# A linear attention and expert block: the products with the chunk states set together ahead of the numerators, chunk states by quarters, three tiles brought by TensorE, a new order of the work

## The chip, the cores and the metric

The kernel runs on one core of one Trainium2 chip. The metric is the device time of one execution in microseconds, lower is better.

## The reference, cut to what matters

```python
x = x + attention(layernorm(x))       # x: 4 batches x 512 tokens x 128
x = x + experts(layernorm(x))
# attention: 16 heads of 8, causal, linear; q, k = relu(.) + 1e-6
kv    = cumsum(k^T v over tokens);  k_cum = cumsum(k)
out   = (q . kv) / max(q . k_cum, 1e-6);  out @ out_w.T + out_b
# experts: softmax of 8 router logits, the best 2 of 8 experts,
# y = gelu(x @ w1[e].T) @ w2[e].T  (128 -> 512 -> 128), weighed and added
```

## The kernel before, in words

Everything is float32. The five engines each run one list of steps that is written out by hand (by a planner), and semaphores tie them. The attention works batch by batch (b = 0 to 3), each batch in four tiles of 128 tokens and eight chunks of 64 tokens.

For a batch: `front_transpose` and `xnT` give the normalised tokens transposed; `front_k`, `front_q`, `front_v` are the projections; ScalarE adds the epsilon to the keys (`keys_eps`), VectorE spreads the queries into `q_exp` by head of a group (`expand_q`, four instructions of 512 columns, line 1076). `score` (lines 717, 724) makes the products of keys and queries within a chunk, for a pair of tiles; ScalarE's `score_out` (528) writes them back in one instruction. `chunk_states` (694) gives sums of k^T v: seven states per batch (the first chunk needs none), as four half tiles of 64 tokens and three whole tiles; the output of a state is 64 columns wide in the PSUM bank. VectorE's `states_even` and `states_odd` (1108, 1110, 1100) add the halves and put each into a 128x128 matrix that is zero outside the heads. `numerator(b, t)` has two parts: the product of the queries of its two chunks with the states before them (741, a stationary of 128 columns, 64 moving columns), and then, when the scores are there, 32 small products with the values (747). `den_sum` (755), `den_max`, `den_reciprocal` and `replicate_rden` (766) give the divisor, `back_divide` (1135) divides, `back_out` (774) projects, `back_x2` adds the residual that GpSimd's `residual_bias` (405) prepared.

Then the router: `back_statistics`, `back_scale` on GpSimd (398), `back_shift`, `back_norm` on ScalarE (541), `back_transpose` (781), `back_logits` (787), `route` in 18 small steps on VectorE (1161 to 1203; step 11 writes `chosen`, 1185), `back_rank` and `count_rows` on TensorE (796 to 814). `sort` on GpSimd sends each batch's rows to their expert by eight indirect DMAs (424). `table` (1228 to 1290) turns counts into the first row and the weights of each of 39 tiles of 128 rows, in three parts: tiles 0 to 8 after batches 0 and 1, 9 to 16 after batch 2, the others after batch 3.

The tile loop: SyncE loads a tile's rows, `rows_in` (825) transposes, `rows_out` (565) copies, `first_weights` (1307) copies a quarter-megabyte slice of w1 to a fixed place, `up` (834), `hidden` (571, gelu), `down` (849), `weigh` (1323, 1325). GpSimd sends a tile's result to its tokens by an indirect DMA (`send`, 439), and SyncE fetches the sums' parts per batch (`results_in`, 364). The last `DIRECT` tiles aren't sent: TensorE adds them to the last batch's tokens by a product with a matrix of zeros and ones (`bring`, 860, built by `find_tokens`). `finish` (1470) and a last addition (1486) end it. A float32 product is two passes, so a matmul counts as two instructions in the profile.

Of the kernel before, what the change touches and what calls it, by code (L numbers as in the profile page):

```python
# [17 lines left out]
P = 128  # L18
# [8 lines left out]
HEADS, HD = 16, 8  # L27
# [16 lines left out]

VW = M * GW + GW
# [8 lines left out]
DIRECT = 4  # L54
# [8 lines left out]
WARM_UP = 20  # L63
# [30 lines left out]
def block_kernel(nc, x, qkv_wT, qkv_bT, v_b, out_wT, out_b, router_wT, w1T, w2T, const, last_tokens, out):  # L94
    with ExitStack() as ctx:
# [52 lines left out]
        v_exp = sb("v_exp", [P, 2, TB * G * VW])  # L148
        odd = sb("odd", [P, TB - 1, 2 * GW])
# [100 lines left out]
        XT_B = (X_B, Y_B, Y_B, X_B)  # L250
        KEY_B = (0, X_B, Y_B, Y_B)
        QUERY_B = (1, Y_B, Y_B, X_B)
        VALUE_B = (NUM_B, X_B, Y_B, X_B)
        K_TOK_B = (NUM_B + 1, X_B, X_B, X_B)
        STATE_B = (Y_B, X_B, X_B, Y_B)
        DEN_B = (X_B, Y_B, Y_B, Y_B)
        OUT_B = (X_B, Y_B, Y_B, X_B)
        X2T_B = (Y_B, Y_B, X_B, X_B)
        LOGIT_B = (Y_B, Y_B, X_B, X_B)
        RANK_B = (Y_B, X_B, Y_B, Y_B)  # L260
# [23 lines left out]
        def v_diag(b):  # L284


            return v_exp[:, b % 2].rearrange("p (h c) -> p h c", c=GW + HD)[:, :, 0:HD]
# [6 lines left out]
        def v_block(b, half, m, t, g):  # L294

            at = (t * G + g) * VW + m * GW
            return v_exp[C * half:C * half + C, b % 2, at:at + GW]
# [89 lines left out]
        def _(pool):  # L387
# [65 lines left out]
            front_scale(1)  # L453
            front_scale(2)
            residual_bias(0)
            product(0)
            residual_bias(1)
            residual_bias(2)
            product(1)
            front_scale(3)  # L460
            back_scale(0)
            product(2)
            back_scale(1)
            sort(0, 0, 4)
            product(3)
            sort(0, 4, 8)
            sort(1, 0, 2)
            back_scale(2)
            sort(1, 2, 8)
            residual_bias(3)  # L470
            sort(2, 0, 1)
            back_scale(3)
            sort(2, 1, 8)
# [11 lines left out]
        def _(act):  # L485
# [87 lines left out]
            front_xT(0)  # L573
            front_k(0)
            front_norm(1, 0, TB)
# [3 lines left out]
            front_norm(2, 0, TB)  # L579
            front_k(1)  # L580
            keys_eps(1)
            score_out(0, 0)
            score_out(0, 1)
            rden_out(0)
            keys_by_token(1)
            front_xT(2)
            score_out(1, 0)
            front_k(2)
            keys_eps(2)
            score_out(1, 1)  # L590
            rden_out(1)
            front_norm(3, 0, 2)
            keys_by_token(2)
            back_norm(0, 0, TB)
            front_norm(3, 2, 4)
            back_x2T(0)
# [3 lines left out]
            front_k(3)  # L600
            back_exp(0)
            back_norm(1, 0, TB)
            keys_eps(3)
            rden_out(2)
            back_x2T(1)
            score_out(2, 1)
            back_logits(1)
            keys_by_token(3)
            back_exp(1)
            score_out(3, 0)  # L610
            back_norm(2, 0, TB)
            rden_out(3)
            back_x2T(2)
            score_out(3, 1)
# [3 lines left out]
            rows_out(1, 1)  # L618
            hidden(0, 0)
            rows_out(2, 2)  # L620
            hidden(1, 1)
            back_norm(3, 0, 2)
            rows_out(3, 3)
            back_norm(3, 2, 4)
            hidden(2, 2)
            back_x2T(3)
            rows_out(4, 4)
            back_logits(3)
            hidden(3, 3)
            rows_out(5, 5)  # L630
            back_exp(3)
# [17 lines left out]
        def _(pe):  # L649
            def front_transpose(b):  # L650
                if b == 0:
                    pe.wait_ge(s_cst, 16)
                pe.wait_ge(s_xn1, TB * (b + 1))
                for t in range(TB):
                    mm = pe.transpose(ps[:, XT_B[b], P * t:P * t + P], xn[:, t], cs["ident"])
                mm.then_inc(s_xTp, 1)
# [26 lines left out]
            def chunk_states(b):  # L683
# [4 lines left out]
                v_by_tile = v_diag(b).rearrange("p (t h) e -> p t h e", t=TB)  # L688


                def outer(t, first, last, n):
                    for r in range(0, G, 2):
                        v = v_by_tile[0:n, t, M * r:M * r + 2 * M].unsqueeze(1).to_broadcast([n, last - first, 2 * M, HD])
                        mm = pe.matmul(ps[GW * r:GW * r + 2 * GW, STATE_B[b], 2 * GW * first:2 * GW * last].rearrange(  # L694
                            "p (c h e) -> p c h e", c=last - first, e=HD),
                            k_tok[0:n, t, GW * r:GW * r + 2 * GW], v, start=(n == C and t == 0), stop=True,
                            skip_group_check=True)
                    return mm
# [29 lines left out]

            def numerator(b, t):

                n = TB * b + t
                if t == 0:
                    pe.wait_ge(s_state, 2 * (b + 1))
                    pe.wait_ge(s_v, b + 1)
                    pe.wait_ge(s_q, b + 1)
                    if b > 0:
                        pe.wait_ge(s_att, 2 * b)
                for half in range(2):
                    c = 2 * t + half
                    if c > 0:  # L740
                        pe.matmul(ps[:, NUM_B + half, C * t:C * t + C], states[:, b % 2, slot(c)], qT[:, b % 2, C * c:C * c + C],  # L741
                                  start=True, stop=False, skip_group_check=True)
                pe.wait_ge(s_sc, n // 2 + 1)
                for m in range(M):
                    for g in range(G):
                        for half in range(2):
                            mm = pe.matmul(ps[GW * g:GW * g + GW, NUM_B + half, C * t:C * t + C],  # L747
                                           v_block(b, half, m, t, g), scores[C * half:C * half + C, n // 2 % 2, g, t % 2, m],
                                           start=(m == 0 and 2 * t + half == 0), stop=(m == M - 1), skip_group_check=True)
# [123 lines left out]
            front_transpose(0)  # L873
            front_k(0)
            front_q(0)
# [3 lines left out]
            pe.wait_ge(s_xT, 1)  # L879
            front_k(1)  # L880
            front_q(1)
            score(0, 0)
            pe.wait_ge(s_k, 2)
# [3 lines left out]
            pe.wait_ge(s_den, 1)  # L887
            front_v(1)
            score(0, 1)
            numerator(0, 0)  # L890
            pe.wait_ge(s_v, 2)
            pe.wait_ge(s_state, 1)
            replicate_rden(0)
            numerator(0, 1)
            pe.wait_ge(s_rdr, 1)
            front_transpose(2)
            pe.wait_ge(s_rdr, 1)
            keys_by_token(1)
            numerator(0, 2)
            score(1, 0)  # L900
            pe.wait_ge(s_xT, 3)
            den_sum(1)
            chunk_states(1)
            numerator(0, 3)
            pe.wait_ge(s_den, 2)
            front_k(2)
            score(1, 1)
            pe.wait_ge(s_state, 3)
            back_out(0)
            pe.wait_ge(s_k, 3)  # L910
            front_q(2)
            numerator(1, 0)
            pe.wait_ge(s_x2, 1)
            pe.wait_ge(s_q, 3)
            replicate_rden(1)
            numerator(1, 1)
# [4 lines left out]
            numerator(1, 2)  # L921
            pe.wait_ge(s_v, 3)
# [4 lines left out]
            numerator(1, 3)  # L927
            back_logits(0)
            pe.wait_ge(s_state, 5)
            front_transpose(3)  # L930
            pe.wait_ge(s_lg, 1)
            back_out(1)
            score(2, 0)
            pe.wait_ge(s_x2, 2)
            front_k(3)
            front_v(3)
            pe.wait_ge(s_k, 4)
            back_rank(0)
            numerator(2, 0)
            pe.wait_ge(s_v, 4)  # L940
            pe.wait_ge(s_rt, ROUTE * 0 + 14)
            replicate_rden(2)
            score(2, 1)
            pe.wait_ge(s_rdr, 3)
            back_transpose(1)
            pe.wait_ge(s_rdr, 3)
            front_q(3)
            back_logits(1)
            numerator(2, 1)
            numerator(2, 2)  # L950
            numerator(2, 3)
            pe.wait_ge(s_q, 4)
# [32 lines left out]
            for j in range(0, 2):  # L985
                tile(j)
# [534 lines left out]
```

## Time and profile before

| | us |
|---|---|
| runs, median (lowest to highest) of 3 | 180.09 (179.84 to 183.41) |
| profiled execution, its own time | 181.85 |
| profiled execution, span | 180.1 |
| TensorE busy | 163.4 (91%) |
| VectorE busy | 122.1 (68%) |
| ScalarE busy | 78.8 (44%) |
| GpSimd busy | 89.3 (50%) |

The span is the time from the first to the last instruction of one profiled execution; busy times are shares of it. The profiled execution's own time is 1.75 us above its span. Mean granted TensorE clock: 0.96 of full.

### The profile page before, as it was taken

The numbers are of one execution on the slowest core, as the hardware profiler recorded it, in microseconds if no ns is written. First come the engines' busy times: TensorE is split into PE (matmuls) and PEld (weight loads), VectorE is DVE, ScalarE is ACT, GpSimd is POOL, SyncE is SP. The second block draws the span as 40 slices with busy tenths as digits, with TensorE's granted clock in tenths as the row PEclk, the third lists the DMA queues.
The fourth block names the chain that finished last, engine by engine and source line by source line (L and its number), as shares of the span: only waits on it lengthen the run. The fifth ranks groups of instructions, "written<-read, shape, count | busy, mean of one in ns | idle before, by whom it ended". The sixth has DMA issues, their size and how long they took to land.

```text
span 180.1 us, 7003 instructions
## 1 busy us (share of the span) xinstructions
PE 163.4 (91%) x2499; PEld 138.1 (77%) x2499; DVE 122.1 (68%) x416; ACT 78.8 (44%) x150; POOL 89.3 (50%) x94
## 2 busy tenths in 40 slices
PE   7888999999989979792998979988999999999992
PEld 2453786578856865482897879987999999999982
DVE  7798791898884985987767647777444444446674
ACT  2178456457377213650366634333344344353310
POOL 6337440023024877770267447777777555456200
PEclk9999999999999997998599969999999999999999
DMA  5999800000000111111221124432344332106674
GB/s 153 274 317 426 312 21 4 4 4 4 4 2 19 52 47 50 47 49 45 63 60 61 48 61 119 107 113 67 97 115 118 100 99 63 51 28 188 182 216 133
DMA packets 19905, 17.66 MB, mean 98 GB/s; under 512 B 2589, under 2 KB 18335, under 8 KB 19616
## 3 DMA queue, kind: packets, MB, share of 16 engines
q1 hardware_dynamic: 17728, 13.03, 24.4%
q0 software_dynamic: 2144, 4.19, 7.0%
q8 instruction: 21, 0.34, 0.8%
q14 instruction: 12, 0.10, 0.2%
HBM read 10.91 MB, written 6.55 MB: 97 GB/s over the span
## 4 chain that ended last, share of the span: by engine, by line
PE 69%; DVE 18%; issue 6%; ACT 2%; DVEq 2%; POOL 2%; ACTq 0%; POOLq 0%
PE ps L834 17%; PE ps L849 17%; PE ps L747 4%; PE ps L724 4%; PE ps L872 4%; PE ps L694 3%; PE ps L774 3%; PE ps L741 2%; PE ps L825 2%; PE ps L717 2%; DVE q_exp L1076 2%; DVE w1e L1307 2%; DVEq L1304 1%; PE ps L662 1%; DVE x L1470 1%
## 5 line engine op out<-in xcount | busy, mean ns | idle before, releaser
L849 PE MATMUL ps<-w,hid 128*128 x312 | 42.6, 281 | 2.7 <-ACT hid L571 1.2
L439 POOL DMA_INDIRECT results<-ys,dest x35 | 35.5, 1013 | 18.7 <-DVE ys L1325 8.9
L424 POOL DMA_INDIRECT sorted_rows<-rows,slots x32 | 31.8, 994 | 24.4 <-DVE rows L1203 16.2
L834 PE MATMUL ps<-xsT,w1e 128*128 128x128 f32 x312 | 42.7, 282 | 0.1
L849 PEld LDWEIGHTS ps<-w,hid 128*128 128x128 f32 x312 | 38.7, 195 | 3.4 <-issue 3.4
L834 PEld LDWEIGHTS ps<-xsT,w1e 128*128 128x128 f32 x312 | 39.3, 198 | 0.7 <-ACT xsT L565 0.5
L565 ACT COPY xsT<-ps 128x128 f32<-128x128 f32 x39 | 10.3, 266 | 43.3 <-PE ps L825 43.3
L1307 DVE COPY w1e<-w 128x512 f32 x39 | 17.5, 448 | 16.9 <-issue 12.2
L571 ACT ACTIVATE hid<-ps 128x512 f32<-128x512 f32 x39 | 23.4, 601 | 3.0 <-PE ps L834 2.4
L1325 DVE TENSOR_SCALAR ys<-ps,xs 128x128 f32<-128x128 f32 x39 | 13.5, 347 | 16.5 <-PE ps L849 16.5
L528 ACT ACTIVATE scores<-ps 128x2048 f32<-128x2048 f32 x8 | 15.0, 1877 | 11.6 <-PE ps L724 11.6
L398 POOL TENSOR_TENSOR rstd<-veps,power 128x4 f32<-128x4 f32 x4 | 4.3, 1068 | 22.2 <-DVE veps L1027 22.2
L747 PE MATMUL ps<-scores,v_exp 64*32 64x64 f32 x1024 | 14.3, 224 | 0.1
L747 PEld LDWEIGHTS ps<-scores,v_exp 64*32 64x32 f32 x1024 | 11.5, 105 | 1.5 <-issue 0.3
L825 PE MATMUL ps<-cst,xs 128*128 128x128 f32 x39 | 10.7, 280 | 0.0
L724 PE MATMUL ps<-q_exp,kT 32*64 32x256 f32 x256 | 9.6, 412 | 0.0
L541 ACT ACTIVATE rows<-x,shift,rstd 128x256 f32<-128x256 f32 x16 | 8.4, 593 | 2.6 <-DVE shift L1031 2.6
L741 PE MATMUL ps<-qT,states 128*128 128x64 f32 x56 | 9.1, 279 | 0.0
L741 PEld LDWEIGHTS ps<-qT,states 128*128 128x128 f32 x56 | 7.6, 190 | 1.8 <-issue 0.9
L1076 DVE TENSOR_SCALAR q_exp<-qT,cst 128x512 f32<-128x512 f32 x16 | 8.6, 596 | 0.1
L724 PEld LDWEIGHTS ps<-q_exp,kT 32*64 32x64 f32 x256 | 5.0, 141 | 4.6 <-issue 4.1
L414 POOL TENSOR_TENSOR prod<-qT,kcum 128x512 f32<-128x512 f32 x4 | 5.3, 1332 | 6.2 <-issue 4.9
(138 smaller groups left out, 239.6 us busy)
## 6 DMA issues: line engine op xcount, KB each, us to landing
xs<-sorted_rows SPq DMA_DIRECT2D x39, 65.5 KB, 1.9
w<-w1T SPq DMA_DIRECT2D x1, 2048.0 KB, 10.3
w<-w2T SPq DMA_DIRECT2D x1, 2048.0 KB, 14.7
q_exp<-results SPq DMA_DIRECT2D x8, 256.0 KB, 4.9
x_tok<-x SPq DMA_DIRECT2D x4, 256.0 KB, 3.4
out<-x SPq DMA_DIRECT2D x3, 256.0 KB, 3.8
results<-ys,dest POOLq DMA_INDIRECT x35, 2.3
sorted_rows<-padding SPq DMA_DIRECT2D x8, 65.5 KB
```

Source lines behind the costliest of these rows:

```text
L424: pool.indirect_dma_start(out=sorted_rows[:, :], out_offset=bass.IndirectOffsetOnAxis(ap=slots[:, t, k:k + 1], axis=0), in_=rows[:, t, k, ...
L439: pool.indirect_dma_start(out=results[:, :], out_offset=bass.IndirectOffsetOnAxis(ap=dest[t][:, 0:1], axis=0), in_=ys[t][:], in_offset=Non ...
L528: act.activation(scores[:, n % 2].rearrange("p g t m i -> p g (t m i)"), ps[:, 0:G], ACT.Relu).then_inc(s_sc, 1)
L571: act.activation(hid[t % 2][:], ps[:, HID_B + t % 2], ACT.Gelu).then_inc(s_hid, 1)
L724: mm = pe.matmul(ps[C * half:C * half + C, g, M * C * t:M * C * (t + 1)].rearrange("p (m i) -> p m i", m=M), kT[GW * g:GW * g + GW, b % 2, ...
L741: pe.matmul(ps[:, NUM_B + half, C * t:C * t + C], states[:, b % 2, slot(c)], qT[:, b % 2, C * c:C * c + C], start=True, stop=False, skip_g ...
L747: mm = pe.matmul(ps[GW * g:GW * g + GW, NUM_B + half, C * t:C * t + C], v_block(b, half, m, t, g), scores[C * half:C * half + C, n // 2 % ...
L825: pe.transpose(ps[:, ROWS_B + t % 2, 0:P], xs[t][:, 0:D], cs["ident"]).then_inc(s_rowsp, 1)
L834: mm = pe.matmul(ps[:, HID_B + t % 2, P * c:P * c + P], w1e[t % W1S][:, P * c:P * c + P], xsT[t % 2][:], start=True, stop=True)
L849: mm = pe.matmul(ps[:, RES_BS[t % 2], 0:D], hid[t % 2][:, P * c:P * c + P], w2[:, bass.ds(w + D * c, D)], start=(c == 0), stop=(c == HC - 1))
L1307: dve.tensor_copy(w1e[t % W1S][:], w1[:, bass.ds(w, H)]).then_inc(s_w1e, 1)
L1325: dve.tensor_scalar(ys[t][:], ps[:, RES_BS[t % 2], 0:D], xs[t][:, D:D + 1], None, ALU.mult).then_inc(s_res, 1)
```

## The change

1. `from_before(b)` makes all seven products of a batch with its states at once, ahead of `numerator(b, 0)`, as 14 matmuls of half the stationary columns (64), each pair on the two halves of the array's columns. The numerators only add to them.
2. `chunk_states` works on four groups of 32 key channels rather than two of 64: 28 matmuls per batch for 14, a state 32 columns wide in the bank rather than 64. `odd` is half as wide, so the first two instructions of `states_even` read and write 96 columns, not 192.
3. The values' padded layout is turned (`VW`, `v_diag`, `v_block`): 2080 columns to clear at the start, not 2560, twice.
4. `DIRECT` is 3, not 4; `WARM_UP` is 17 matmuls, not 20.
5. The orders of all engines and the PSUM banks of the steps are new. `front_transpose` waits for each normalised tile by itself.

```diff
-VW = M * GW + GW
+VW = HD + TB * G * GW
-DIRECT = 4
+DIRECT = 3
-WARM_UP = 20
+WARM_UP = 17
...
-        odd = sb("odd", [P, TB - 1, 2 * GW])
+        odd = sb("odd", [P, TB - 1, GW])
...
 def outer(t, first, last, n):
-    for r in range(0, G, 2):
-        v = v_by_tile[0:n, t, M * r:M * r + 2 * M].unsqueeze(1).to_broadcast([n, last - first, 2 * M, HD])
-        mm = pe.matmul(ps[GW * r:GW * r + 2 * GW, STATE_B[b], 2 * GW * first:2 * GW * last]...,
-            k_tok[0:n, t, GW * r:GW * r + 2 * GW], v, ...)
+    for g in range(G):
+        v = v_by_tile[0:n, t, g].unsqueeze(1).to_broadcast([n, last - first, M, HD])
+        mm = pe.matmul(ps[GW * g:GW * g + GW, STATE_B[b], GW * first:GW * last]...,
+            k_tok[0:n, t, GW * g:GW * g + GW], v, ...)
...
+def from_before(b):
+    pe.wait_ge(s_state, 2 * (b + 1))
+    pe.wait_ge(s_q, b + 1)
+    if b > 0:
+        pe.wait_ge(s_att, 2 * b)
+    for c in range(1, CHUNKS):
+        for r in range(2):
+            here = slice(2 * GW * r, 2 * GW * r + 2 * GW)
+            pe.matmul(ps[here, NUM_B + c % 2, C * (c // 2):C * (c // 2) + C], states[:, b % 2, slot(c), here],
+                      qT[:, b % 2, C * c:C * c + C], start=(c <= 2), stop=False, skip_group_check=True)
+
 def numerator(b, t):
-    for half in range(2):
-        c = 2 * t + half
-        if c > 0:
-            pe.matmul(ps[:, NUM_B + half, C * t:C * t + C], states[:, b % 2, slot(c)], qT[:, b % 2, C * c:C * c + C],
-                      start=True, stop=False, skip_group_check=True)
```

What the new orders move (the steps that the prediction speaks of):

- TensorE, start: `front_q(0)` goes ahead of `front_k(0)`; `front_k(1)` goes from before `score(0, 0)` to after `chunk_states(0)`.
- TensorE, middle: `back_rank(0)` goes from before `numerator(2, 0)` to after it and after a wait for `rden_out(2)`. `score(3, 0)` goes ahead of `keys_by_token(3)`, and `chunk_states(3)` ahead of `back_out(2)`.
- TensorE, before the tiles: was `count_rows(1)`, `back_rank(2)`, `back_out(3)`, `rows_in(0)`; is `back_out(3)`, a wait, `count_rows(1)`, `back_rank(2)`, `rows_in(0)`. `back_transpose(3)` and `back_logits(3)` come after `tile(0)`, `count_rows(2)` and `back_rank(3)` after `tile(3)`, with `up(5)` and `rows_in(6)` now behind them.
- VectorE: `back_divide(3)` and `back_x2(3)` go ahead of the second half of `route(2)`, which writes `chosen`. In the last table `weigh(9)` goes ahead of its steps 11 to 17, and `weigh(10)` waits for one `first_weights` behind them, not three.
- GpSimd: `residual_bias(0)` and `(1)` go ahead of `front_scale(2)`, `residual_bias(3)` from after `sort(1)` to after `front_scale(3)`.
- ScalarE: `front_norm(1)` goes ahead of `front_k(0)`, `back_norm(3, 0, 2)` ahead of `hidden(0)`.

## Rows read from the trace of the kernel before

**Rows 1.** The stretches of ten us: busy time of each engine, granted clock, DMA.

```profile
30.00:40.00 10.00, 10.00 (x282) 7.20 (x283) 8.04 (x22) 5.88 (x7) 0.57 (x1) 1.00 0.01 3
...
80.00:90.00 10.00, 6.56 (x172) 5.81 (x172) 7.01 (x31) 1.54 (x4) 1.25 (x2) 0.69 0.21 50
```

**Rows 2.** TensorE and VectorE in order of time, start of the kernel (start, us, what).

```profile
1.17 6.51 PE L872 MATMUL ps<-ones 128*128 128x512 bf16 x20 [1.17 <-POOL ones L447]
...
6.09 1.12 DVE L1053 TENSOR_SCALAR xn<-x_tok,mv,rstd 128x128 f32<-128x128 f32 x4 [0.51 <-POOL rstd L392]
```

**Rows 3.** TensorE in order of time, a numerator's two parts of batch 1 and batch 2's states.

```profile
41.60 0.56 PE L741 MATMUL ps<-qT,states 128*128 128x64 f32 x4
42.08 0.86 PE L747 MATMUL ps<-scores,v_exp 64*32 64x64 f32 x64
42.87 0.43 PE L755 MATMUL ps<-prod,cst 128*32 128x128 f32 x8
43.23 1.49 PE L694 MATMUL ps<-v_exp,k_tok 64*64 64x64 f32 x28
```

**Rows 4.** VectorE in order of time, batch 3's states, the first table, batch 2's routing, a division.

```profile
71.96 0.36 DVE L1108 COPY odd<-ps 128x192 f32<-128x192 f32 x1 [1.75 <-PE ps L694]
...
78.39 1.90 DVE L1285 TENSOR_SCALAR room<-tiles_at 128x8 f32<-128x8 f32 x1
...
85.15 0.19 DVE L1185 TENSOR_TENSOR chosen<-sel 128x32 bf16<-128x32 f32 x1
...
85.49 0.74 DVE L1135 TENSOR_TENSOR attT<-ps,rden_rep 128x256 f32<-128x256 f32 x2
```

**Rows 5.** GpSimd: the first sort, what follows the second; SyncE: first load; its landing.

```profile
55.66 1.19 POOL L424 DMA_INDIRECT sorted_rows<-rows,slots  x1 [3.55 <-DVE rows L1203]
...
78.97 1.29 POOL L405 TENSOR_TENSOR x<-x_tok,b_out 128x512 f32<-128x512 f32 x1
...
81.33 30.92 SPq L349 DMA_DIRECT2D xs<-sorted_rows  x17
...
xs<-sorted_rows SPq DMA_DIRECT2D x39, 65.5 KB, 1.9
```

**Rows 6.** TensorE in order of time, before the first tile and after batch 3's ranks.

```profile
81.33 0.86 PE L747 MATMUL ps<-scores,v_exp 64*32 64x64 f32 x64
85.49 0.46 PE L814 MATMUL ps<-chosen,ones 128*128 128x8 bf16 x12 [3.30 <-DVE chosen L1185]
...
86.39 2.05 PE L774 MATMUL ps<-w_out,attT 128*128 128x128 f32 x8
88.22 0.64 PE L825 MATMUL ps<-cst,xs 128*128 128x128 f32 x2
...
104.57 2.07 PE L849 MATMUL ps<-w,hid 128*128 x8 [1.24 <-ACT hid L571]
```

**Rows 7.** ScalarE in order of time, around the first hidden tile.

```profile
89.18 1.28 ACT L571 ACT_TABLE_LOAD   x1
90.96 0.60 ACT L571 ACTIVATE hid<-ps 128x512 f32<-128x512 f32 x1 [0.50 <-PE ps L834]
...
93.28 1.09 ACT L541 ACTIVATE rows<-x,shift,rstd 128x256 f32<-128x256 f32 x2 [0.55 <-DVE shift L1031]
```

**Rows 8.** TensorE in order of time, two tiles around the last table.

```profile
120.09 1.15 PE L849 MATMUL ps<-w,hid 128*128 x8 [0.51 <-issue]
...
123.03 1.15 PE L849 MATMUL ps<-w,hid 128*128 x8 [0.79 <-DVE ys L1325]
```

**Rows 9.** The end: TensorE, VectorE, GpSimd, and a transfer's issue to landing.

```profile
171.30 1.06 PE L860 MATMUL ps<-ys,scores 128*128 128x128 f32 x8
...
175.32 1.48 DVE L1470 TENSOR_TENSOR x<-x,q_exp 128x512 f32<-128x512 f32 x2
...
167.12 1.21 POOL L439 DMA_INDIRECT results<-ys,dest  x1 [0.68 <-issue]
...
q_exp<-results SPq DMA_DIRECT2D x2, 256.0 KB, 3.2
```

More of the change, by code:

```diff
@@ L930, in _ @@
             front_transpose(3)
+            numerator(1, 3)
+            score(2, 0)
+            pe.wait_ge(s_xT, 4)
+            back_out(1)
             pe.wait_ge(s_lg, 1)
-            back_out(1)
-            score(2, 0)
+            front_k(3)
+            from_before(2)
             pe.wait_ge(s_x2, 2)
-            front_k(3)
-            front_v(3)
             pe.wait_ge(s_k, 4)
+            replicate_rden(2)
+            numerator(2, 0)
+            pe.wait_ge(s_rdr, 3)
             back_rank(0)
-            numerator(2, 0)
@@ L940, in _ @@
[L940 to L945, printed above, removed]
             pe.wait_ge(s_rdr, 3)
             front_q(3)
+            score(2, 1)
+            pe.wait_ge(s_rt, ROUTE * 0 + 14)
+            back_transpose(1)
+            numerator(2, 1)
+            pe.wait_ge(s_q, 4)
+            front_v(3)
             back_logits(1)
-            numerator(2, 1)
@@ L963, in _ @@
             chunk_states(3)
-            score(3, 1)
-            numerator(3, 0)
             pe.wait_ge(s_rt, ROUTE * 1 + 14)
             pe.wait_ge(s_tab, TAB_AT[0] + 1)
+            back_out(2)
+            score(3, 1)
+            from_before(3)
+            numerator(3, 0)
             pe.wait_ge(s_state, 7)
+            pe.wait_ge(s_x2, 3)
             replicate_rden(3)
+            numerator(3, 1)
+            numerator(3, 2)
             pe.wait_ge(s_rdr, 4)
             back_transpose(2)
-            numerator(3, 1)
@@ L984, in _ @@
             pe.wait_ge(s_w2, 16)
-            for j in range(0, 2):
-                tile(j)
-            up(3, 3)
-            rows_in(4, 4, 0)
-            pe.wait_ge(s_x2, 4)
-            back_transpose(3)
-            back_logits(3)
-            down(2, 2)
-            tile(3)
-            up(5, 5)
-            rows_in(6, 6, 0)
+            tile(0)
             pe.wait_ge(s_rt, ROUTE * 2 + 14)
             pe.wait_ge(s_tab, TAB_AT[1] + 1)
+            back_transpose(3)
+            up(2, 2)
+            back_logits(3)
+            rows_in(3, 3, 0)
+            down(1, 1)
+            for j in range(2, 4):
+                tile(j)
+            pe.wait_ge(s_x2, 4)
             count_rows(2)
             back_rank(3)
-            down(4, 4)
-            for j in range(5, 18):
+            for j in range(4, 18):
                 tile(j)
@@ L1450, in _ @@
             first_weights(16, 16)
+            weigh(13, 1, 1)
+            weigh(14, 2, 1)
             first_weights(17, 17)
[L1452 removed]
+            weigh(15, 3, 1)
             first_weights(18, 18)
[L1454 to L1459 removed]
+            for j in range(16, 18):
+                first_weights(j + W1S, j)
+                weigh(j, j % RING, j // RING)
             for j in range(18, PEELED):
```

297 lines of the change are left out of this document (144 added, 153 removed).

## Prediction

> **What bounds the kernel now.** I read the table by stretches first, then the engines in order of time. In the attention TensorE has no gap: 10.00 of 10 us from 30 to 40 [rows 1]. From 80 to 90 it is busy for 6.56 us at a mean granted clock of 0.69, so partly at 1.2 GHz rather than 2.4 [rows 1]: it ends the last numerator at 82.2, idles 3.30 us for `chosen` of batch 2 (written at 85.34), counts and ranks, makes `back_out(3)` in 1.83 us (start to next start) and reaches `rows_in(0)` only at 88.22 [rows 4, 6]. Then 39 tiles follow almost without a gap to the end. So a stage before the tiles is worth what it moves `rows_in(0)`, and what happens among the first tiles can give that back.
>
> Two chains lead to `rows_in(0)`. The one on VectorE and TensorE ends at 88.22. The one on GpSimd is shorter: its first descriptor starts at 55.66, sixteen of them (a pitch of some 1.27) and a few small steps end when line 405 starts, at 78.97; the rows have landed and SyncE issues the first load at 81.33, which lands 1.9 later: 83.2 [rows 5]. The second chain is therefore 5.0 us ahead, and becomes the bound if the first gains more.
>
> **The change part by part.**
>
> *Products with the states.* Before, 14 passes per batch; four take 0.48 us from their start to that of the next group, 0.12 each, 1.68 in all [rows 3]. After, 28 passes with half the stationary columns. The trace has no such pass; nearest is the chunk-state group, which loads 64 columns too: 28 passes in 1.49, 0.053 each, so 1.49 [rows 3]. Bounds: as dear as the old pass, 28 x 0.12 = 3.36 (+1.7 per batch); as cheap as a pass of line 747, 0.79/64 = 0.012, 0.35 (-1.3). I take -0.2 per batch. The numerators keep their 0.79.
>
> *Chunk states by quarters.* 28 passes become 56 with half the stationary and half the moving columns. Half of 0.053 each gives 1.49 as now. Bounds: 56 x 0.053 = 2.97 (+1.5 per batch) and 56 x 0.012 = 0.7 (-0.8). `den_sum`, also 32 columns wide, pays 0.36/8 = 0.045 with 128 moving columns [rows 3], which speaks for the upper side; I take 0. On VectorE two instructions of 192 columns take 96: at 0.36 each [rows 4] between nothing and half, some 0.2 per batch.
>
> *Start.* The warm-up ends at 7.68, the last normalised tile at 7.21 [rows 2]. With 17 matmuls (0.33 each) it would end at 6.7 and the transposes follow tile by tile: the first transposed batch is 0.8 earlier. The smaller clearing on VectorE and GpSimd is hidden behind the first load; should it not be, it gives at most 0.4 (a fifth of a clearing that takes about 2 us). Against it, `residual_bias(0)` and `(1)` now stand on GpSimd where VectorE spreads batch 0's queries. That the two hinder each other the trace shows: `room`, an 8-column step, takes 1.90 us from 78.39, until line 405 ends at 80.26 [rows 4, 5]; its neighbours take 0.17. Two such steps are 2.6 us, so the spreading may come up to 2.6 late; I take 1.2. The start thus gives nothing (-0.8 to +1.8).
>
> The Trainium skill says of this ("SBUF — State Buffer", Who interferes with whom) that VectorE in a two-port mode and GpSimd exclude each other for a whole instruction, and that which was issued first decides. The trace agrees in the 1.90 us. By that rule all 2.6 could fall on the spreading, or none.
>
> *First sort.* `back_rank(0)` now stands behind `from_before(2)` (1.49) and `numerator(2, 0)` (0.79), +2.3 at worst; against it other steps, `front_v(3)` among them, moved out from ahead of it. I take the first descriptor at 56.6, +0.9 (-0.5 to +2.3). The GpSimd chain then gives `rows_in(0)` at 83.2 + 0.9 = 84.1. Behind it on GpSimd is every later sort, with 4 us or more to spare.
>
> *Last states and first table.* VectorE idles 1.75 us before batch 3's states, for TensorE [rows 4]; `chunk_states(3)` now stands ahead of `back_out(2)`, so these 1.75 go. `residual_bias(3)` is no longer beside the first table, so the 1.90 shrinks to 0.17: 1.7 go. `back_divide(3)` (0.74) and `back_x2(3)` (0.7, the same columns) come ahead of `chosen`: +1.4. `back_out(3)` runs meanwhile beside VectorE's first half of the routing. `chosen` at 85.34 - 1.75 - 1.7 + 1.4 = 83.3, count and rank 0.9 (85.49 to 86.39 [rows 6]): 84.2. Both chains meet at 84.2: `rows_in(0)` 4.0 us earlier.
>
> *Among the first tiles.* Here I expect part of it to go back. `back_norm(3, 0, 2)` now stands ahead of `hidden(0)` on ScalarE, and waits for `back_shift(3)`, which VectorE reaches some 3.6 us after `chosen` (statistics 1.5, a weights copy 0.7, the rest of the routing 1.2, a shift 0.2; my estimate from the same steps in the page). That is 86.9; then 1.09 for the norm and 1.28 for the table load [rows 7] put the first gelu at 89.3, against 90.96: 1.7 earlier, not 4.0. Queued behind that wait on ScalarE are `hidden(0)` and all copies of rows; `down(0)` and all that TensorE does after it wait for them. TensorE idles about 2.5 us more there, and may stay at 1.2 GHz. One tile's `up` and `rows_in` less stand before the last ranks, and TensorE's wait of 1.24 before 104.57 [rows 6] has room to shrink by 0.8. So `down(4)` comes 2.5 earlier.
>
> *Last table.* TensorE waited 0.51 and 0.79 for VectorE, which had put table steps and three weight copies ahead of `weigh(9)` and `weigh(10)` [rows 8]. In the new order one of the waits goes and the other is about 0.4: -0.9.
>
> *Three tiles brought.* Eight passes less, 0.9 (171.30 to 172.20) [rows 9]. But tile 35 is now sent by GpSimd: the last send moves from 167.12 to about 169.0. It had queued behind six large fetches; alone its landing is faster, so the last batch's parts can be fetched 0.4 later than now (at worst 1.9). Their landing takes 3.2 us [rows 9] after an issue at about 171.2, about 1 us before VectorE wants the second at 176.1 (half way in the 1.48 from 175.32 [rows 9]). Wanted 0.9 earlier and 0.4 later there, it costs 0.3: -0.6 in all (-0.9 to +0.9).
>
> *Sum*, against the profiled execution's own time: 181.85 - 2.5 - 0.9 - 0.6 = 177.85, a ratio of 0.978; on the median of the runs, 180.09, this is 176.1. The profiled execution stands 1.0% above that median.
>
> **The rivals.**
>
> A. *The early tiles swallow more.* The wait of `hidden(0)`, TensorE at 1.2 GHz behind it, and a late `back_rank(0)` with the residual steps in front of it. Two us more at 1.2 GHz cost 1.0, the start at its bad end 1.5: 178.6. For it: `back_out(3)` took 1.83 where eight such passes take about 0.9 at 2.4 GHz; TensorE falls back easily here.
>
> B. *Everything moves as `rows_in(0)` does.* The shift is there in time, TensorE keeps 2.4 GHz through the shorter gap, and the attention gains its lower bounds: 2.5 us more, 173.6. Against it: ScalarE's order as written.
>
> C. *The narrow passes don't run side by side.* Each half product then costs a full old pass: +1.7 for the products and +1.5 for the states in a batch. TensorE has no gap in batches 0 to 2 (and batch 3 has idle time to hide it), so 9.6 us come on top of the 4.0 gained: 185.7. It decides from about 0.085 us per half product on: there the 84 of three batches cost 2.7 more, and their 168 passes of states, at 0.035 rather than 0.027, 1.3, together the 4.0. For it: twice the instructions; against it: the 64-column passes of rows 3 at 0.053.
>
> The Trainium skill ("TensorE: Matmul & The Clock Gate", What overlaps and what doesn't) says that a weight load overlaps a running matmul only when the row group differs. The half products all use all rows, so by it they would be C. The states of now use all rows in 12 of 28 passes and still average 0.053, so the trace doesn't bear it out.
>
> D. *The new split of the products does nothing* (a pass of half width costs half): the forecast within 0.5, as I counted only 0.2 per batch for it; no case of its own.
>
> **How the numbers follow.** Chances: forecast 0.47, A 0.24, B 0.16, C 0.13. The forecast's own spread is two us to both sides, from the bounds above; a little over half of it lies below 176.5, which is 2% under the median (2% is about what a measurement of this kernel can tell from no change). Faster by over 2%: 0.26 + 0.16 + some of A, 0.46. Slower: C and the far end of A, 0.14. The rest, 0.40, is within 2%. The range goes from under B to the slow end of A, 172.8 to 181.4, and leaves out most of C and a little below B. The likeliest case's own is 174.1 to 178.1.
>
> **What would show it.** `rows_in(0)` near 84 and both chains within a us of each other; `room` at 0.17; the 28 half products of a batch in 1.3 to 1.7; 56 passes of states in 1.2 to 2.5; the first gelu near 89; no idle of VectorE before line 1108 of batch 3; one wait of TensorE at the last table; the last fetch issued 0.4 later against the end. I am wrong if a pass of 64 columns takes over 0.085, if the first descriptor of GpSimd starts after 58, or if the first tiles wait for something that I haven't named.

## The result, and the profile after

The changed kernel takes 175.6 us (median of 4 runs, 174.65 to 176.46), the kernel before beside it 179.97 (4 runs). The ratio is 0.9707, 95% interval [0.9646, 0.9768]: faster by 2.9%. A ratio, here and below, is an estimate over the fast executions of both kernels, so it isn't quite the quotient of the two medians (0.976 here), and the profiles of two experiments below, the early first sort and the memset, are of slower executions. Forecast: 176.1, range 172.8 to 181.4. The profiled execution took 175.18 us, span 173.4. Against the profiled execution of before (181.85) that is 6.7 us less, where I had summed 4.0. The good agreement of the medians thus hides errors of size; the ratio I gave, 0.978, is just outside the interval.

Stretches of the changed kernel (columns as in rows 1):

```profile
30.00:40.00 10.00, 9.74 (x277) 6.63 (x276) 7.41 (x21) 7.13 (x9) 2.47 (x3) 1.00 0.02 3
80.00:90.00 10.00, 6.50 (x56) 5.84 (x56) 7.97 (x44) 4.77 (x10) 4.53 (x5) 0.61 0.28 69
```

It is bound as before: TensorE is busy for 9.74 us of the ten from 30 to 40, then comes a weak stretch where the tiles begin. There its granted clock is lower than before, 0.61 for 0.69, so the stretch isn't better used; it holds other work. First the narrow passes (TensorE in order of time; they answer to [rows 3]):

```profile
50.53 1.04 PE L737 MATMUL ps<-qT,states 128*64 128x64 f32 x28
...
64.63 0.93 PE L692 MATMUL ps<-v_exp,k_tok 64*32 64x32 f32 x56
```

28 half products take 1.04 us, 56 state passes 0.93, against some 1.7 and 1.49 before. TensorE's busy time fell from 163.4 to 156.6 us. Then the start, TensorE, VectorE and GpSimd ([rows 2]):

```profile
1.18 6.18 PE L874 MATMUL ps<-ones 128*128 128x512 bf16 x17 [1.18 <-POOL ones L447]
7.20 0.60 PE L654 MATMUL ps<-cst,xn 128*128 128x128 f32 x4
...
9.78 1.16 DVE L1035 SCALAR_TENSOR_TENSOR shift<-mv,rstd 128x4 f32<-128x4 f32 x1 [0.25 <-DVE first_row L1349]
...
9.66 2.49 POOL L405 TENSOR_TENSOR x<-x_tok,b_out 128x512 f32<-128x512 f32 x2
```

`shift`, a step of four columns, takes 1.16 us beside line 405, as `room` had taken 1.90 [rows 4, 5]. The first table and batch 2's routing on VectorE, the sort and the load ([rows 4, 5]):

```profile
74.46 0.17 DVE L1289 TENSOR_SCALAR room<-tiles_at 128x8 f32<-128x8 f32 x1
...
76.55 0.76 DVE L1139 TENSOR_TENSOR attT<-ps,rden_rep 128x256 f32<-128x256 f32 x2 [0.17 <-PE ps L749]
...
81.09 0.19 DVE L1189 TENSOR_TENSOR chosen<-sel 128x32 bf16<-128x32 f32 x1
...
55.48 1.19 POOL L424 DMA_INDIRECT sorted_rows<-rows,slots  x1 [2.54 <-DVE rows L1207]
...
77.52 1.03 POOL L424 DMA_INDIRECT sorted_rows<-rows,slots  x1 [0.30 <-issue]
...
80.94 8.61 SPq L349 DMA_DIRECT2D xs<-sorted_rows  x8
```

TensorE and ScalarE at the first tiles ([rows 6, 7]):

```profile
81.43 0.47 PE L816 MATMUL ps<-chosen,ones 128*128 128x8 bf16 x12 [2.10 <-DVE chosen L1189]
...
82.75 0.48 PE L827 MATMUL ps<-cst,xs 128*128 128x128 f32 x1 [0.28 <-DMA xs<-sorted_rows]
84.84 0.47 PE L827 MATMUL ps<-cst,xs 128*128 128x128 f32 x1 [1.62 <-DMA xs<-sorted_rows]
...
88.66 1.15 PE L851 MATMUL ps<-w,hid 128*128 x8 [0.17 <-ACT hid L570]
...
98.83 1.06 PE L851 MATMUL ps<-w,hid 128*128 x8
...
85.52 1.09 ACT L540 ACTIVATE rows<-x,shift,rstd 128x256 f32<-128x256 f32 x2
86.63 1.28 ACT L570 ACT_TABLE_LOAD   x1
87.92 0.60 ACT L570 ACTIVATE hid<-ps 128x512 f32<-128x512 f32 x1
```

`rows_in(0)` stands 5.5 us earlier than before (82.75 for 88.22), but TensorE waited for VectorE, then for the first tile's rows, then 1.62 for the second's. So `down(0)` is only 3.1 earlier (91.76 before), and `down(4)` is 5.7 earlier (104.57 before, [rows 6]). The first two `up` ran at half the clock: 16 passes take 3.27 us at 85.11, 2.81 before and about 2.0 at the full clock (8 take 1.06, and the next 0.9 more). What happens between `down(0)` and `down(6)` is the largest single piece of the gain. In the kernel before:

```profile
91.76 1.08 PE L849 MATMUL ps<-w,hid 128*128 x8
...
96.96 1.06 PE L787 MATMUL ps<-w_rt,xn2T 128*128 128x8 f32 x8 [0.67 <-ACT xn2T L548]
...
106.44 1.66 PE L834 MATMUL ps<-xsT,w1e 128*128 128x128 f32 x8
...
109.94 1.06 PE L849 MATMUL ps<-w,hid 128*128 x8
```

It waits 0.67 us for the transposed rows of batch 3 and 1.24 for the gelu of tile 4, and behind that wait its granted clock is 0.57 and 0.58 in the two stretches of 2 us from 104 to 108: `down(4)` takes 2.07 and the next `up` 1.66, where 1.06 is usual. The changed kernel has neither wait, the clock stays at 1.00, and `down(6)` stands at 103.20 for 109.94: 6.7 us earlier, which is the whole difference at the end. The last table and the end ([rows 8, 9]), TensorE, then GpSimd, SyncE and VectorE:

```profile
115.47 1.21 PE L851 MATMUL ps<-w,hid 128*128 x8 [0.72 <-DVE ys L1329]
...
121.90 0.33 PE L827 MATMUL ps<-cst,xs 128*128 128x128 f32 x1 [0.54 <-DMA xs<-sorted_rows]
122.74 1.15 PE L851 MATMUL ps<-w,hid 128*128 x8 [0.52 <-issue]
...
163.03 1.41 POOL L439 DMA_INDIRECT results<-ys,dest  x1 [0.68 <-issue]
...
156.19 10.47 SPq L364 DMA_DIRECT2D q_exp<-results  x8
...
168.63 1.50 DVE L1477 TENSOR_TENSOR x<-x,q_exp 128x512 f32<-128x512 f32 x2
```

### The profile page after: what moved, and what is told of

Its sections match the earlier page's. It is cut to its first block, busy times and chain, and to the rows that moved or that the text cites. A ratio compares the mean times of both kernels' runs of the same rounds, so it can differ in the third digit from the quotient of the medians.

```text
span 173.4 us, 7323 instructions
## 1 busy us (share of the span) xinstructions
PE 156.6 (90%) x2656; PEld 130.6 (75%) x2656; DVE 118.2 (68%) x416; ACT 79.2 (46%) x150; POOL 90.9 (52%) x95
## 4 chain that ended last, share of the span: by engine, by line
PE 52%; issue 13%; DMA 11%; POOL 10%; DVE 9%; SPq 2%; ACT 1%; POOLq 0%; DVEq 0%
PE ps L851 15%; PE ps L836 14%; POOL sorted_rows L424 6%; PE ps L749 4%; DMA xs<-sorted_rows 3%; PE ps L722 2%; PE ps L827 2%; DMA sorted_rows<-padding 2%; POOL results L439 2%; DMA q_exp<-results 2%; PE ps L661 2%; PE ps L737 2%; PE ps L692 2%; DMA x_tok<-x 2%; DMA results<-ys,dest 2%
## 5 line engine op out<-in xcount | busy, mean ns | idle before, releaser
L439 POOL DMA_INDIRECT results<-ys,dest x36 | 36.7, 1018 | 19.0 <-DVE ys L1329 9.5
L851 PE MATMUL ps<-w,hid 128*128 x312 | 41.7, 277 | 1.6 <-DVE ys L1329 0.7
L851 PEld LDWEIGHTS ps<-w,hid 128*128 128x128 f32 x312 | 37.9, 192 | 2.4 <-issue 2.4
L398 POOL TENSOR_TENSOR rstd<-veps,power 128x4 f32<-128x4 f32 x4 | 5.0, 1252 | 23.1 <-DVE veps L1031 23.1
L749 PE MATMUL ps<-scores,v_exp 64*32 64x64 f32 x1024 | 15.2, 224 | 0.5 <-issue 0.4
L749 PEld LDWEIGHTS ps<-scores,v_exp 64*32 64x32 f32 x1024 | 12.0, 105 | 4.4 <-issue 3.5
L392 POOL TENSOR_TENSOR rstd<-veps,power 128x4 f32<-128x4 f32 x4 | 4.4, 1089 | 8.9 <-DVE veps L1031 8.9
L722 PE MATMUL ps<-q_exp,kT 32*64 32x256 f32 x256 | 9.0, 387 | 0.0
L827 PEld LDWEIGHTS ps<-cst,xs 128*128 128x128 f32 x39 | 5.7, 147 | 3.0 <-DMA xs<-sorted_rows 3.0
```

The costliest lines, as they stand in the source:

```text
L439: pool.indirect_dma_start(out=results[:, :], out_offset=bass.IndirectOffsetOnAxis(ap=dest[t][:, 0:1], axis=0), in_=ys[t][:], in_offset=Non ...
L722: mm = pe.matmul(ps[C * half:C * half + C, g, M * C * t:M * C * (t + 1)].rearrange("p (m i) -> p m i", m=M), kT[GW * g:GW * g + GW, b % 2, ...
L827: pe.transpose(ps[:, ROWS_B + t % 2, 0:P], xs[t][:, 0:D], cs["ident"]).then_inc(s_rowsp, 1)
L851: mm = pe.matmul(ps[:, RES_BS[t % 2], 0:D], hid[t % 2][:, P * c:P * c + P], w2[:, bass.ds(w + D * c, D)], start=(c == 0), stop=(c == HC - 1))
```

## The experiments

A ratio is to the kernel before in the same group of runs; 0.01 is 1.8 us. Two intervals that overlap leave a difference open.

**The narrow passes, both ways.** In the changed kernel, back to the old widths:

```diff
-  for r in range(2): pe.matmul(ps[here, ...], states[:, b % 2, slot(c), here], ...)
+  pe.matmul(ps[:, NUM_B + c % 2, ...], states[:, b % 2, slot(c)], ...)
-  for g in range(G): ... k_tok[0:n, t, GW * g:GW * g + GW]       # 32 columns
+  for r in range(0, G, 2): ... k_tok[..., GW * r:GW * r + 2 * GW]  # 64, odd and v_exp as before
```

> The changed kernel with its new orders, but products and chunk states of full width as before (seven products of 128 stationary columns per batch, states in two groups of 64, the old layout of the values). The trace of the changed kernel has 0.96 us for a batch's products and 0.86 for its states; of the kernel before 1.68 and 1.42. So this kernel gives TensorE 1.3 us per batch more. Theory 'passes' (the narrow passes carry the gain, as TensorE has no gap in batches 0 to 2): the first sort starts 3.5 to 3.9 us later than at 55.5, and about 3.5 of the 4.4 us go: 179 us. Theory 'orders' (the orders carry it; the saved passes run into waits): the first sort starts at most 1.5 later, 176 to 177.5 us.

Measured 177.13 us, ratio 0.9761 [0.971, 0.9811]. And in the kernel before, with its orders, the narrow passes put in place:

```diff
+  for r in range(2): pe.matmul(ps[here, ...], states[..., here], ...)   # in numerator
+  for g in range(G): ... k_tok[0:n, t, GW * g:GW * g + GW]
```

> The kernel before with its old orders, but each product with a state as two of 64 stationary columns and the chunk states by four groups of 32. Theory 'passes': TensorE is 1.3 us per batch ahead, the first sort and the first tile start 3 to 4 us earlier, 176 us. Theory 'orders': the first tile's start hangs on VectorE's chain (the first table with its 1.9 us step, the routing of batch 2), which this does not touch; it moves by at most 1 us: 179 to 180 us. A half product left in place costs 0.034 us a pass as in the changed kernel; if it is the standing together that makes them cheap, it is nearer 0.05.

Measured 180.47 us, ratio 0.9941 [0.9904, 0.9978]. TensorE in order of time, the changed kernel with wide passes:

```profile
38.47 1.77 PE L734 MATMUL ps<-qT,states 128*128 128x64 f32 x14
...
66.83 1.49 PE L691 MATMUL ps<-v_exp,k_tok 64*64 64x64 f32 x28
...
83.33 0.46 PE L813 MATMUL ps<-chosen,ones 128*128 128x8 bf16 x12 [2.52 <-DVE chosen L1186]
...
85.14 0.47 PE L824 MATMUL ps<-cst,xs 128*128 128x128 f32 x1 [0.78 <-DMA xs<-sorted_rows]
```

Per batch the narrow passes save 0.7 (1.77 to 1.04) and 0.56 (1.49 to 0.93), 5.2 in four; TensorE's busy time is 161.0 with wide passes and 156.6 with narrow. Of this 1.1 us (0.6%, interval 0.2 to 1.0) reach the end on the old orders, and 1.0 to 1.9 (0.5 to 1.1%, against the two timings of the changed kernel, 0.9707 and, below, 0.9654; the intervals overlap) on the new. Both kernels end the attention with TensorE waiting for `chosen` (2.10 and 2.52): what is saved there is mostly waited away. The larger part of the gain, 2.4%, is there without the narrow passes. With wide passes the first sort starts 2.2 later (57.68 for 55.48), more than the 1.5 that I had allowed for the orders' case, though the time fell into its range.

The two kernels also tell narrowness from standing together. All products of batch 1 with the states, each group from its start to the next start, take 1.81 us wide and in place (before), 1.71 wide and together (changed, wide), 1.41 in halves and in place (before, narrow), and 0.97 in halves and together (changed). Setting them together alone gives 0.1; the halves alone give 0.4, and together another 0.4.

**The tail.** In the changed kernel, nothing else:

```diff
-DIRECT = 3
+DIRECT = 4
```

> The changed kernel with four tiles brought by TensorE rather than three. The prediction gave 0.6 us to the smaller number. From the traces: eight passes more are 0.9 us on TensorE near the end, and the last send comes a tile earlier, so the last fetch no longer ends behind them (in the changed kernel the last addition waits about 0.2 us for it). Theory 'work': 0.6 to 0.9 slower, 176.3 us. Rival 'fetch bound': the last fetch sets the end in the changed kernel, so a tile more costs nothing or gains: 175 to 175.6.

Measured 176.43, ratio 0.97 [0.9647, 0.9753]: against the two timings of the changed kernel that is -0.1 and +0.8 us, no difference that can be told. The traces fit the rival: in the changed kernel's second profile (of the control below) the last `finish` waits for the last fetch, and with four tiles brought it doesn't:

```profile
167.95 1.51 DVE L1477 TENSOR_TENSOR x<-x,q_exp 128x512 f32<-128x512 f32 x2 [0.82 <-DMA q_exp<-results]
```

**The lock, in the changed kernel.** By the lock I mean that a VectorE step beside GpSimd's addition of 512 columns (1.25 us) is held for about as long as the addition runs.

```diff
             residual_bias(2)
-            residual_bias(3)
...
             sort(1, 3, 8)
+            residual_bias(3)
```

> The changed kernel with the last residual step of GpSimd back behind the second sort, as in the kernel before. Theory 'lock': it runs beside VectorE's first table or routing of batch 2 and holds up one small step there by 1 us or more; as in the changed kernel the sort chain (first load at 80.9) and the VectorE chain (chosen at 81.3) end together, the first tile comes 0.5 to 1.5 later: 176.1 to 177 us. Rival 'no overlap': the table is over by 75 and the sort ends at 78.6, so the step falls on the routing, whose small steps it does not hold up: no change, 175.6.

Measured 176.73, ratio 0.9713 [0.9664, 0.9762]. Its VectorE and GpSimd:

```profile
79.51 1.36 DVE L1167 TENSOR_TENSOR hit<-score_all 128x32 f32<-128x32 f32 x1
...
79.53 1.28 POOL L405 TENSOR_TENSOR x<-x_tok,b_out 128x512 f32<-128x512 f32 x1
```

The same `hit` takes 0.19 us without line 405 beside it. The lock is shown; its price at the end, 0.1 to 1.1 us, is not resolved.

**A control and three edits of the changed kernel.** The changed kernel again, as it is:

> The changed kernel itself, as the control of this group: 0.9707 of the kernel before, within its interval (0.9646 to 0.9768); nothing but the start's transfers should move its trace, by 0.5 us at most.

Measured 174.53, ratio 0.9654 [0.958, 0.9728]. Its TensorE:

```profile
84.36 0.69 PE L827 MATMUL ps<-cst,xs 128*128 128x128 f32 x2 [2.32 <-DMA xs<-sorted_rows]
...
88.96 1.06 PE L851 MATMUL ps<-w,hid 128*128 x8
```

The first load was issued at 80.94, as in the other execution, but `rows_in(0)` comes 1.6 later and takes both tiles at once; `down(0)` differs by 0.3. The first landing took 1.8 us in the one and 3.4 in the other, but in TensorE's list `rows_in(1)` stands ahead of `up(0)`, and that one starts at 84.84 or just behind 84.36. The waits near 122 are absent here. With the first sort earlier (the steps that feed it were moved on VectorE and ScalarE to match):

```diff
-            replicate_rden(2)
+            back_rank(0)
             numerator(2, 0)
+            replicate_rden(2)
...
-            back_rank(0)
```

> The changed kernel, with batch 0's ranks ahead of numerator(2, 0), its routing finished ahead of back_shift(1), and its exp ahead of keys_eps(3): the first sort starts about 1.3 us earlier (54.2 rather than 55.5) and with it the whole chain of GpSimd, the first load near 79.8 and the second tile's rows near 83.7 rather than 84.8. Theory 'loads bound' (the first tiles wait for the rows of tile 1 alone): down(0) 1.1 us earlier, 0.6% faster. Theory 'gelu bound' (the forecast's: hidden(0) waits behind back_norm(3, 0, 2) for back_shift(3), which this doesn't move): the first gelu at 87.3 rather than 87.9, down(0) at most 0.6 earlier, 0 to 0.3% faster. Theory 'VectorE bound': chosen of batch 2 at 81.3 doesn't move, nor rows_in(0), no change.

Measured 175.35, ratio 0.9673 [0.9599, 0.9746]: no gain. Its GpSimd:

```profile
54.88 1.28 POOL L424 DMA_INDIRECT sorted_rows<-rows,slots  x1 [1.11 <-DVE rows L1208]
...
68.11 0.97 POOL L424 DMA_INDIRECT sorted_rows<-rows,slots  x1 [1.73 <-DVE rows L1208]
```

It starts 0.6 earlier and then waits 1.73 for VectorE's `rows` of batch 1, which came later. With `back_norm(3, 0, 2)` behind `hidden(0)` on ScalarE, as before the change:

```diff
-            back_norm(3, 0, 2)
             hidden(0, 0)
+            back_norm(3, 0, 2)
```

> The changed kernel with hidden(0) ahead of back_norm(3, 0, 2). If the wait for back_shift(3) in front of the first gelu costs 2.3 us, as the forecast had it, down(0) comes 1 to 2 us earlier and the end with it, 174 us. If the second tile's rows (84.8) set the pace, TensorE is busy with up(0) and up(1) until 88.2 in either order, and nothing moves by more than 0.2 us; back_transpose(3) then may come 0.5 later.

Measured 176.28, ratio 0.9731 [0.9655, 0.9808]: no gain. `down(0)` stood at 89.04, with `rows_in(0)` at 84.42. And with the padding issued ahead of tile 15 instead of tile 17:

```diff
-                if j == PART_ENDS[1]:
+                if j == 15:
                     for e in range(E):
```

> The changed kernel with the eight padding transfers ahead of load(15) rather than of load(17). In its trace TensorE waits 0.54 us at 121.9 for rows and 0.52 after it, since load(17) is issued at 119.9, 3.1 us after the last padding transfer. Here they start near 103, as soon as SyncE gets there, and load(17) is issued by 116. Theory: both waits go, 1.0 us, 0.6% faster. Rival: the loads of tiles 15 and 16 come 8 us later and TensorE waits for these instead (needed near 117), or the sort of batch 3, landed at about 112.5, is next: 0 to 0.5 us.

Measured 175.06, ratio 0.9687 [0.9629, 0.9744]: the wait for the rows at 122 goes, one of 0.51 comes at 118.86, no gain.

**The orders, one by one, on the kernel before.** First only `residual_bias(3)` on GpSimd:

```diff
             front_scale(3)
+            residual_bias(3)
...
             sort(1, 2, 8)
-            residual_bias(3)
```

> The kernel before, with only GpSimd's residual_bias(3) moved from behind sort(1) to right behind front_scale(3). Theory (orders): in the kernel before, VectorE's `room` at 78.39 took 1.90 us because GpSimd's bias addition ran beside it; moved, `room` takes 0.17, chosen(2) ends 1.7 us earlier (about 83.6), rows_in(0) stands at 86.5 instead of 88.22, and the median is near 178.9 to 179.7, ratio about 0.99. Rival: in the trace of the narrow passes on the old orders `room` already took 0.17 with nothing moved, so the 1.90 was a chance of one execution; then the median is within 0.4 us of before, ratio 0.998 to 1.002.

Measured 179.41, ratio 0.9903 [0.9866, 0.9939]. `room` takes 0.17, `rows_in(0)` stands at 86.52, 1.7 earlier, and the end gains 1.0% (0.6 to 1.3), about 1.7 us, as much as the forecast gave the lock. In the profiles less of it passes the first tiles: `down(0)` is 0.7 earlier (91.06 for 91.76) and `down(6)` 0.9. The rival rested on the narrow passes on old orders; but there the lock had only moved to a weights copy (VectorE, then GpSimd, of that kernel):

```profile
79.36 1.70 DVE L1309 COPY w1e<-w 128x512 f32 x2 [0.91 <-DVE taken L1292]
...
79.14 1.29 POOL L405 TENSOR_TENSOR x<-x_tok,b_out 128x512 f32<-128x512 f32 x1
```

Such a copy takes 0.43 alone. Then the same kernel with the projection out of the way too:

```diff
-            count_rows(1)                        # TensorE
-            back_rank(2)
             back_out(3)
+            count_rows(1)
+            back_rank(2)
...
+            back_divide(3)                       # VectorE
             route(2, 0, 13)
-            back_divide(3)
```

> As the one before, and in addition back_out(3) stands ahead of count_rows(1) and back_rank(2) on TensorE and back_divide(3) ahead of route(2) on VectorE. Theory (orders): the first table's rows_in(0) then waits for nothing but chosen(2) and GpSimd's first load (81.3 plus 1.9 to landing), stands at 84.5 to 85.5 instead of 88.22, and the kernel gains 2 to 3 us, ratio 0.983 to 0.989: most of what the changed kernel gains, with the old wide passes. Rival: back_divide(3) ahead of route(2) delays chosen(2) by its 0.7 us, rows_in(0) goes only to 87.2, and the ratio is 0.993 or above.

Measured 181.17, ratio 0.9981 [0.9945, 1.0018]: the gain of the run above is lost again. Its VectorE:

```profile
82.54 0.76 DVE L1135 TENSOR_TENSOR attT<-ps,rden_rep 128x256 f32<-128x256 f32 x2 [1.14 <-PE ps L747]
...
85.67 0.19 DVE L1185 TENSOR_TENSOR chosen<-sel 128x32 bf16<-128x32 f32 x1
```

The division waits for the last numerator, which TensorE ends at 82.5 here (82.2 in the kernel before, [rows 6]), and the whole routing waits behind it. In the changed kernel the division starts at 76.55 and waits 0.17; even with wide passes it starts at 78.77, because there `chunk_states(3)` stands at 66.83 rather than 70.42. The move pays only after that other move.

**Which chain holds the first tile?** A 1.84 us memset of an unused tile on GpSimd, ahead of `sort(1, 0, 3)` in the changed kernel:

> The changed kernel with a 1.84 us memset of an unused tile on GpSimd ahead of sort(1,0,3). Theory (GpSimd's sort and its loads set the start of the tables): first load 80.94 to 82.7, rows_in(0) and down(0) 1.5 to 1.8 us later, and 1.3 to 1.8 us at the end: 176.4 to 177.2 where the changed kernel has 174.5 to 175.6. Rival (VectorE's chosen(2) sets it, and GpSimd has slack): 0.3 us or less at the end.

Measured 178.12, ratio 0.9778 [0.9724, 0.9833], 0.7 to 1.2% above the changed kernel's 0.9707 and 0.9654, 1.3 to 2.2 us. The intervals overlap, by a little only with the second: GpSimd has little slack or none. But it doesn't tell the chains apart, for VectorE's goes through GpSimd too. Its VectorE:

```profile
74.44 0.16 DVE L1037 SCALAR_TENSOR_TENSOR shift<-mv,rstd 128x4 f32<-128x4 f32 x1 [1.51 <-POOL rstd L399]
...
84.68 0.19 DVE L1191 TENSOR_TENSOR chosen<-sel 128x32 bf16<-128x32 f32 x1
```

Batch 2's scale stands in GpSimd's list between descriptors of the second sort; `shift` waited 1.51 for it. `chosen` came 3.6 and the first load 2.4 later than in the changed kernel's profile, of which 0.8 were there at the first descriptor already (56.29 for 55.48).

**The lock at the start.**

```diff
-            residual_bias(0)
-            residual_bias(1)
             front_scale(2)
             product(0)
+            residual_bias(0)
+            residual_bias(1)
```

> The changed kernel with residual_bias(0) and (1) moved on GpSimd behind product(0). Theory: they ran beside VectorE's shift(1) at 9.78, which took 1.16 us instead of 0.16, and q_exp at 11.64 with 1.19; moved, both go back, the first batches start about 1 us earlier, and 0.5 to 0.8 us of it reach the end (about 174.0). Rival: the same additions beside VectorE's steps behind product(0) cost as much there, or GpSimd's sort chain starts no earlier; then the time is within 0.3 us of the changed kernel's, or later by up to 1 us.

Measured 173.42 (172.88 to 173.74, 6 runs), ratio 0.9559 [0.9522, 0.9597], the fastest kernel of the study. VectorE, GpSimd, SyncE and TensorE:

```profile
9.85 0.16 DVE L1035 SCALAR_TENSOR_TENSOR shift<-mv,rstd 128x4 f32<-128x4 f32 x1 [0.24 <-DVE first_row L1349]
...
16.14 2.50 POOL L405 TENSOR_TENSOR x<-x_tok,b_out 128x512 f32<-128x512 f32 x2
...
79.51 2.98 SPq L349 DMA_DIRECT2D xs<-sorted_rows  x3
...
87.29 1.99 PE L851 MATMUL ps<-w,hid 128*128 x8
```

To see what the lock alone is worth, compare with the run that has the norm late: in both, the first query projection starts at 8.37 or 8.38, and `score(0, 0)` at 16.13 with the additions early, 15.14 with them late, 1.0 us. Against the changed kernel's profile the first descriptor starts at 54.11 for 55.48, the first load is issued 1.4 earlier, and `down(0)` starts 1.4 earlier. Then part of it goes back in these executions: `down(0)` still ran at the low clock (1.99 for 1.15), and `down(6)` is 0.5 earlier than in the changed kernel's first profile, 0.7 than in its second, 1.4 than with the norm late. The ratio is 1.0 to 1.5% below the changed kernel's (its interval lies apart from that of the first timing and overlaps the second's by 0.002), 1.7 to 2.7 us. I had expected 0.5 to 0.8; what the timings show beyond the 1.0 of the start is not explained.

## Why the prediction was right, and which terms were not

*Products and states.* I took -0.2 per batch and it was -1.3. The term is mis-sized: I priced a half product by the old state pass (0.053), and from start to start it costs 0.96/28 = 0.034; a state pass costs 0.86/56 = 0.015. Rival C, which needed 0.085, falls. The Trainium skill ("TensorE: Matmul & The Clock Gate", What overlaps and what doesn't) lets a weight load overlap a running matmul only across row groups; by that I had rival C, 3.4 us for the 28, and the trace has 1.04 with all of them on all rows. Weight loads do overlap without that: from 132 to 142, where every pass uses all rows, matmuls and weight loads are each busy for 10.00 of the 10 us. And the 5 us of TensorE time brought only 1 to 2 at the end, because `rows_in(0)` hangs on `chosen` and on the first loads.

*Start.* "Gives nothing" was right in sum and wrong in its parts: the transposes came 0.3 earlier, not 0.8, and the lock took 1.0 of my 1.2. That I named the lock and then let it stand as a cost is what the last experiment repays.

*First sort.* Forecast 56.6, measured 55.48; the cheaper passes came ahead of it, and with wide ones it starts at 57.68.

*Last states and first table.* The mechanism held, but one term was half of what it should be. Batch 3's states are added from 66.10, not 71.96, and `back_x2(2)` and its statistics (2.1) now come behind them: 3.8 where I took 1.75, which is why `chosen` ends at 81.28 and not 83.3. The rest is as forecast: `room` at 0.17, no wait of VectorE before batch 3's states, both chains within a us of each other (82.5 when the ranks end on TensorE, 82.7 when the rows are there), at 82.75 and not 84.2. The 1.7 of the lock, alone on the kernel before, was timed at 1.7 (1.1 to 2.4). The division and the projection ahead of `chosen`, which I put at +1.4 with the batch 3 states simply earlier, are worth having only as a pair with `chunk_states(3)`.

*Among the first tiles.* This step failed, in two places. I had the wait of `hidden(0)` for `back_norm(3, 0, 2)` give back 2.3 of the 4.0, and a shorter wait later return 0.8, so that `down(4)` would gain 2.5; it gained 5.7. The first place: TensorE waited 0.17 for that gelu, which started at 87.92 and not 89.3, and to put the norm back behind it gained nothing. What took time there instead was the second tile's rows: 1.62 in the one execution, 2.32 for both in the other. The second place, which the forecast saw only in part: from `down(0)` to `down(6)` the kernel before takes 18.18 us and the changed one 14.54. I had 0.8 of the 1.24 wait go; the whole of it went, with it the 0.67 before the logits and the low clock behind it, 3.6 us in all. It belongs to the orders: in the four profiles with the old ones the stretch takes 17.7 to 18.2 us, whatever the width of the passes, and in the ten with the new ones 14.4 to 15.5. No run moves these steps alone, so which of them does it (the transpose and logits of batch 3 that now come before `down(1)`, or `up(5)` and `rows_in(6)` that now fill the time of the gelu of tile 4) is read from the lists and not shown.

Rival A falls with it, though TensorE did run at the low clock for longer than before there. Rival B (2.5 us below the sum, so 175.35 on the profiled execution's scale) has the number of the profiled execution, 175.18, but not its way: B had TensorE keep 2.4 GHz up to the first tiles, and its granted clock was 0.50 from 78 to 86. The median, 175.6, lies between the forecast and B.

*Last table.* -0.9 forecast. One wait of 0.72 stayed where 0.51 and 0.79 had been, and two new ones of about 0.5 came in this execution, none of them in the other. From `down(5)` to `down(15)` the kernel before takes 20.77 us, the changed one 21.44 and, in its other execution, 19.95: the term is -0.8 where the two waits stay away and +0.7 where they come. The one edit made for them, the padding earlier, gained nothing.

*Three tiles brought.* -0.6 forecast, nothing measurable (0.97 with four tiles brought). The waiting for the last fetch, 0.82 in one profile where I had 0.3, can take what eight passes save.

So the direction and the middle, the lock and the two chains, were right by their mechanism; that the total came so near is partly luck. Against the profile of before the sum is 2.7 us short: the narrow passes, the earlier states and the stretch behind `down(0)` all gave more than I took, the second tile's rows took some of it, and the two terms at the end, 1.5 together, gave nothing in sum in these two profiles (6.7 at `down(6)` and 6.7 at the end). How the gain of the new orders, about 1.4% beyond the lock of `residual_bias(3)`, divides in the timed runs wasn't separated; in the profiles of the changed kernel with wide passes and of the kernel before, 2.8 of 4.9 us fall between `down(0)` and `down(6)`.

## What to carry to other kernels

Look first for short VectorE steps that take a microsecond: each sits beside a GpSimd operation, and moving that operation gave 1.0% in one place and 1.0 to 1.5% in another (in a third, where two chains met, nothing that could be told), while 5 us less work on TensorE gave 0.5 to 1.1%. Follow one step, such as `down(k)`, through both profiles: where its distance changes is where the time was gained, and here that was a stretch which no term of the forecast covered in full. Where two chains meet within a us, shortening one engine's work buys little, and a reordering pays only if what it then waits for is already early: test it with its partner, not alone. When two costs of a forecast sit side by side, check each by its own run, since a right total can hide two wrong terms.

## What the runs showed of the hardware

- A pass of 64 stationary columns with full rows costs 0.034 us from start to next start in a row of 28 and one of 32 columns with 32 moving ones 0.015, against 0.12 for 128 columns: twice the passes cost 0.57 of what the whole ones did (0.96 for 1.68 in a batch), not more. The same half passes in groups of four or eight between other work cost 0.048 to 0.065 (0.38 for eight, 0.26 for four).
- VectorE steps of 4 to 32 columns, 0.16 to 0.19 us alone, take 1.16 to 1.90 beside GpSimd's addition of 512 columns (1.25 us each). The Trainium skill ("SBUF — State Buffer", Who interferes with whom) has a VectorE operation with two inputs in SBUF contend with a GpSimd operation that reads SBUF; `hit` at 1.36 agrees. The record of `room` starts 0.58 before that of the addition, at 78.39 for 78.97, so not all of its 1.90 is covered by the addition's record. With two additions back to back the step waited for one, not both.
- Landing of a 64 KB load right after the sort varied from 1.8 to 3.4 us between executions; SyncE issued the first ones 1.13 us apart.
- After a wait of 1.24 us in the tile loop TensorE's granted clock fell in the kernel before and in two of its variants (0.50 to 0.67 over the 4 us from 104), and stayed at 1.00 in a third with the same wait (the one with the projection out of the way). It cost the kernel before 1.6 us: `down(4)` and the next `up` take 3.36 from 104.57 to the step behind them, and 1.8 at the full clock.
